# Graph attention: one adjacency buffer reloaded for each phase, four split buffers, eight row buffers

### What is the reference?

```python
def attention_layer(h, adj, W, a1, a2):          # per graph
    Wh = h @ W                                   # 2048 x 256
    f1, f2 = Wh @ a1, Wh @ a2
    e = leaky_relu(f1[:, None] + f2[None, :], 0.2)
    e = where(adj == 0, very_negative, e)
    return softmax(e, axis=-1) @ Wh

h = maximum(layernorm(x), 0)
x = x + attention_layer(h, adj, L0_W, L0_a)      # layer 0
h = maximum(layernorm(x), 0)
x = x + elu(attention_layer(h, adj, L1_W, L1_a)) # layer 1
```

### Which lines change?

`adj_t` loses its buffer for the second graph: it holds one graph, and each of its chunks is reloaded for the next phase's graph as soon as the present phase has made its last edge weights from it, so 64 chunk loads take the place of 32. The second graph's four chunks are no longer loaded before the first phase. `x_in` has eight buffers (XS) where it had four; in the opening the weights are therefore issued, and their extra columns made, after the eighth row tile and not the fourth. The split edge weights `g_hi` and `g_lo` have four buffers (GS) where they had two; the unsplit `g_full` keeps two (GF).

```diff
@@ -38,7 +38,6 @@
     def __init__(self, p, odd, layer, graph, parity):
         self.p, self.odd, self.layer, self.graph, self.parity = p, odd, layer, graph, parity
         self.prev = self.next = None
-        self.adj_after = None
         self.first = isinstance(p, int) and p == 0
 
 
@@ -54,8 +53,9 @@
     K2 = F // P
     FW = F + 2
     FV = F + 1
-    XS = 4
-    GS = 2
+    XS = 8
+    GF = 2
+    GS = 4
 
 
     TILE_AT = {1 + (6 * t) // 5: t for t in range(T)}
@@ -86,7 +86,7 @@
             return ctx.enter_context(nc.semaphore(name))
 
 
-        adj_t = sb("adj_t", [P, 2, NC, T, CH], U8)
+        adj_t = sb("adj_t", [P, NC, T, CH], U8)
         xres = sb("xres", [P, 2, T, F])
         x_in = sb("x_in", [P, XS, F])
         hrow = sb("hrow", [P, 2, F])
@@ -95,7 +95,7 @@
         v_hi = sb("v_hi", [P, T, FW], F32R)
         v_lo = sb("v_lo", [P, T, FW], F32R)
         beta_b = sb("beta_b", [P, N])
-        g_full = sb("g_full", [P, GS, 2, CH])
+        g_full = sb("g_full", [P, GF, 2, CH])
         g_hi = sb("g_hi", [P, GS, 2, CH], F32R)
         g_lo = sb("g_lo", [P, GS, 2, CH], F32R)
         wcat = sb("wcat", [P, 2, K2, FW])
@@ -206,7 +206,6 @@
             a, b = make(2 * r, 0, 1, r - 1), make(2 * r + 1, 1, 0, r + 1)
             a.prev, a.next, b.prev = make(2 * r - 1, 1, 0, r), b, a
             b.next = make(2 * r + 2, 0, 1, r)
-            a.adj_after = r + 1
             return [a, b]
 
         def closing():
@@ -312,10 +311,10 @@
 
         @block.gpsimd
         def _(pool):
-            def adj_load(graph, parity, c):
-                pool.dma_start(adj_t[:, parity, c, :, :], adj[graph, c, :, :, :]).then_inc(adj_loaded[c], 16)
-
-            adj_load(0, 0, 0)
+            def adj_load(graph, c):
+                pool.dma_start(adj_t[:, c, :, :], adj[graph, c, :, :, :]).then_inc(adj_loaded[c], 16)
+
+            adj_load(0, 0)
             nc.gpsimd.memset(ones[:], 1.0)
             nc.gpsimd.memset(minus_half[:], -0.5)
             nc.gpsimd.memset(eps[:], EPS)
@@ -344,18 +343,15 @@
                 for s in range(STEPS):
                     if ph.next is not None and s in TILE_AT:
                         tile_rstd(ph.next.p, TILE_AT[s])
-                    if ph.adj_after is not None and s in FREED_AT:
+                    if ph.next is not None and s in FREED_AT:
                         c = FREED_AT[s]
                         pool.wait_ge(g_made, COLS * ph.p + T * c + T)
-                        adj_load(ph.adj_after, ph.parity, c)
+                        adj_load(ph.next.graph, c)
 
             for t in range(T):
                 tile_rstd(0, t)
                 if t % 4 == 3 and t // 4 + 1 < NC:
-                    adj_load(0, 0, t // 4 + 1)
-            for c in range(NC):
-                pool.wait_ge(adj_loaded[c], 16)
-                adj_load(1, 1, c)
+                    adj_load(0, t // 4 + 1)
             program(pool, phase)
 
 
@@ -365,15 +361,15 @@
 
                 m, i = kt // 2, kt % 2
                 if kt == 0:
-                    dve.wait_ge(adj_loaded[c], 16 * (ph.graph + 1))
+                    dve.wait_ge(adj_loaded[c], 16 * (ph.p + 1))
                     dve.wait_ge(beta_in_012 if c < NC - 1 else beta_in_3, 16 * (ph.p + 1))
                     dve.wait_ge(factors_made, ph.p + 1)
                 if i == 0:
 
-                    wait(dve, g_lo_made, STEPS * ph.p + NQ * c + m - GS + 1)
+                    wait(dve, g_lo_made, STEPS * ph.p + NQ * c + m - GF + 1)
                 nc.vector.scalar_tensor_tensor(
-                    out=g_full[:, m % GS, i, :], in0=beta_b[:, CH * c:CH * c + CH],
-                    scalar=r_col[:, ph.odd, kt:kt + 1], in1=adj_t[:, ph.parity, c, kt, :], op0=ALU.max, op1=ALU.mult).then_inc(g_made, 1)
+                    out=g_full[:, m % GF, i, :], in0=beta_b[:, CH * c:CH * c + CH],
+                    scalar=r_col[:, ph.odd, kt:kt + 1], in1=adj_t[:, c, kt, :], op0=ALU.max, op1=ALU.mult).then_inc(g_made, 1)
 
             def edge_weights_ahead(ph, s, i):
 
@@ -386,7 +382,7 @@
                 k = STEPS * ph.p + s
                 dve.wait_ge(g_hi_made, k + 1)
                 wait(dve, pair_done, k - GS + 1)
-                nc.vector.tensor_tensor(g_lo[:, s % GS, :, :], g_full[:, s % GS, :, :],
+                nc.vector.tensor_tensor(g_lo[:, s % GS, :, :], g_full[:, s % GF, :, :],
                                         g_hi[:, s % GS, :, :].bitcast(F32), ALU.subtract).then_inc(g_lo_made, 1)
 
             def rows_ready(ph, t):
@@ -620,7 +616,7 @@
                 k = STEPS * ph.p + s
                 act.wait_ge(g_made, 2 * k + 2)
                 wait(act, pair_done, k - GS + 1)
-                nc.scalar.activation(g_hi[:, s % GS, :, :], g_full[:, s % GS, :, :], ACT.Copy).then_inc(g_hi_made, 1)
+                nc.scalar.activation(g_hi[:, s % GS, :, :], g_full[:, s % GF, :, :], ACT.Copy).then_inc(g_hi_made, 1)
 
             def edge_high_ahead(ph, s):
                 if s + 1 < STEPS:
```

### What does the profiler show before the change?

How to read it: one execution, slowest core, us unless ns; L and a number is a source line. 1 busy time by engine, 2 the same in 40 slices (tenths; PEclk the granted TensorE clock), 3 DMA queues, 4 the chain that set the end, 5 groups by cost and what they waited for, 6 DMA issues and landing times.

```text
span 2032.0 us, 44116 instructions
## 1 busy us (share of the span) xinstructions
PE 1844.5 (91%) x13952; PEld 1770.4 (87%) x13952; DVE 1723.9 (85%) x2883; ACT 1259.1 (62%) x3057; POOL 637.7 (31%) x1066
## 2 busy tenths in 40 slices
PE   3279999999998999899998999989999899999997
PEld 2279999999998999888998989979899898999997
DVE  1078989989897998789987898878989789898997
ACT  2355666667575665667655676556856567566754
POOL 2142342505243150432405234142432415244000
PEclk8689999999999999999998999989999899999999
DMA  7850101453024510326012440124401254000100
GB/s 107 110 105 12 64 1 38 66 75 76 1 52 65 89 49 17 59 43 115 22 33 46 57 98 23 34 47 58 105 12 42 45 67 101 2 22 11 43 22 32
DMA packets 63026, 104.84 MB, mean 52 GB/s; under 512 B 4416, under 2 KB 54336, under 8 KB 58688
## 3 DMA queue, kind: packets, MB, share of 16 engines
q0 software_dynamic: 4608, 33.56, 16.6%
q1 hardware_dynamic: 58176, 68.30, 10.5%
HBM read 185.60 MB, written 16.91 MB: 100 GB/s over the span
## 4 chain that ended last, share of the span: by engine, by line
PE 66%; DVE 14%; DMA 8%; issue 7%; ACT 2%; POOL 1%; DVEq 1%; SPq 0%; ACTq 0%; POOLq 0%
PE acc L761 18%; PE acc L763 18%; PE acc L762 18%; PE ps_w L723 10%; DVE g_lo L389 6%; DMA x_in<-in_x 6%; DVE g_full L374 5%; PE ps_h L711 2%; ACT g_hi L623 1%; DMA beta_b<-beta_rows 1%; DMA g_full<-in_L_gnn_a 1%; DVE expy L476 1%; DVE stat L401 1%; DVE v_lo L432 1%; DMA beta_rows<-beta_r 0%
## 5 line engine op out<-in xcount | busy, mean ns | idle before, releaser
L761 PE MATMUL acc<-v_hi,g_hi 128*128 128x258 f32 x4096 | 1214.8, 297 | 124.7 <-DVE g_lo L389 111.4
L763 PE MATMUL acc<-v_hi,g_lo 128*128 128x258 f32 x4096 | 1168.0, 285 | 0.0
L762 PE MATMUL acc<-v_lo,g_hi 128*128 128x258 f32 x4096 | 1166.3, 285 | 0.0
L623 ACT ACTIVATE g_hi<-g_full 128x1024 fp32r<-128x1024 f32 x512 | 541.9, 1058 | 658.6 <-PE acc L763 564.8
L761 PEld LDWEIGHTS acc<-v_hi,g_hi 128*128 128x128 f32 x4096 | 784.3, 191 | 150.6 <-DVE g_lo L389 101.9
L374 DVE SCALAR_TENSOR_TENSOR g_full<-beta_b,r_col,adj_t 128x512 f32<-128x512 f32 x1024 | 738.7, 743 | 105.6 <-DMA x_in<-in_x 54.9
L762 PEld LDWEIGHTS acc<-v_lo,g_hi 128*128 128x128 f32 x4096 | 785.7, 192 | 2.2
L763 PEld LDWEIGHTS acc<-v_hi,g_lo 128*128 128x128 f32 x4096 | 783.8, 191 | 0.0
L389 DVE TENSOR_TENSOR g_lo<-g_full,g_hi 128x1024 fp32r<-128x1024 f32 x512 | 625.0, 1221 | 102.3 <-ACT g_hi L623 95.9
L334 POOL TENSOR_TENSOR vareps<-moment,eps 128x1 f32<-128x1 f32 x256 | 120.7, 472 | 939.6 <-DVE moment L407 933.3
L723 PE MATMUL ps_w<-wcat,hcol 128*128 128x258 f32 x960 | 249.0, 381 | 0.0
(11 more groups left out here) (60 smaller groups left out, 1155.4 us busy)
## 6 DMA issues: line engine op xcount, KB each, us to landing
adj_t<-in_adj POOLq DMA_DIRECT2D x32, 1024.0 KB, 14.1
x_in<-in_x SPq DMA_DIRECT2D x128, 128.0 KB, 2.6
xres<-in_x SPq DMA_DIRECT2D x32, 512.0 KB, 9.8
out_x<-xres SPq DMA_DIRECT2D x32, 512.0 KB, 3.0
beta_b<-beta_rows SPq DMA_DIRECT2D x16, 768.0 KB, 4.6
beta_b<-beta_rows SPq DMA_DIRECT2D x16, 256.0 KB, 3.9
wcat<-in_L_gnn_W SPq DMA_DIRECT2D x2, 256.0 KB, 13.3
g_full<-in_L_gnn_a SPq DMA_DIRECT2D x2, 256.0 KB, 14.1
```

Source lines behind the costliest of these rows:

```text
L623: nc.scalar.activation(g_hi[:, s % GS, :, :], g_full[:, s % GS, :, :], ACT.Copy).then_inc(g_hi_made, 1)
L761: nc.tensor.matmul(acc[t][:, 0:FW], hi, v_hi[:, kt, :], start=(kt == 0), stop=False)
L762: nc.tensor.matmul(acc[t][:, 0:FW], hi, v_lo[:, kt, :], start=False, stop=False)
L763: ins = nc.tensor.matmul(acc[t][:, 0:FW], lo, v_hi[:, kt, :], start=False, stop=(kt == T - 1))
```

### What were the times without the change?

| what the profile of before shows | value |
|---|---|
| profiled execution | 2034.09 us, span 2032.0 us |
| TensorE matmul, weight load busy | 1844.5 us (91%), 1770.4 us (87%) |
| VectorE, ScalarE, GpSimd busy | 1723.9 us (85%), 1259.1 us (62%), 637.7 us (31%) |
| mean granted TensorE clock | 0.965 |
| software queue (adjacency) | 33.56 MB written, 16.6% of 16 engines |
| HBM read, written | 185.60 MB, 16.91 MB |
| chain that ended last | PE 66%, DVE 14%, DMA 8%, issue 7% |
| issue to landing, median | adjacency chunk 14.1 us, x tile 2.6 us, first part of beta 4.6 us |

### What was expected?

The prediction took TensorE to bound an undisturbed phase and summed 2034 - 97 (stalls) - 35 (opening) - 5 (split buffers) + 8 (collisions) = 1905 us, with 1872 to 1945 us at 8 chances in 10.

### What happened to the run time?

Run time went down by 2.5%.

The changed kernel takes 1982.38 us (median of four runs, 1981.61 to 1984.56), beside 2033.43 us for the kernel before: a ratio of 0.9754, 95% interval 0.9737 to 0.9771. It is faster by about 51 us; 1905 us had been forecast, with 1872 to 1945 us as the range.

What follows compares the result with a forecast made beforehand.

Steps and rivals of the forecast that it cites:

- a side term of 35 us: In the opening: 25 us saved on waits for x rows and 10 us on the broadcast of beta.
- the main term of 97 us: In the phases: stalls for loads of x go, seven stretches at 13.8 us each, lost clock included.
- TensorE as the limit: In an undisturbed phase TensorE bounds the time: busy 118.67 of 120 us at clock 1.00, with 921 instructions.
- seven stalled stretches: Besides the opening, VectorE waits for loads of x in some seven stretches, 111.6 us in all with the opening.
- the 13.8 us: Cost per stalled stretch: 106 fewer TensorE instructions (815 against 921 in 120 us), at the undisturbed rate.
- That eight row buffers end the stalls: In phases loading x, eight buffers ask for tiles some 33 us ahead, covering a 14.1 us adjacency chunk; 97 us saved.
- 8 us for collisions: Over all phases: doubled adjacency traffic, queue 0 from 16.6% to about 33%, costs 8 us of the gain.
- The feared delay of the beta broadcast: Strongest opposing case: added loads delay beta some 10 us in each of 15 phases, giving 2045 us; slower had chance 0.03.
- 25 us for the rows: In the opening: three x waits stand on the chain; 25 us was taken as the saving there.
- 10 us for beta: In the opening: beta's broadcast takes 15.19 us where 4.6 is usual; moving the second graph's chunks saves 10 us.
- the second term: The opening's beta part: 10 us saved on its broadcast once the second graph's chunks load in the first phase.
- Four split buffers: In the phases: ScalarE and VectorE run further ahead of TensorE, smoothing a few waits for low halves; 5 us saved.

### Why was the prediction right in direction and wrong in size?

**The measured outcome and its main cause.** The change saves 51 us, and 42.0 us of it lie ahead of the first attention matmul, which starts at 69.70 us where it started at 111.70 us. With four row buffers put back alone that matmul starts at 93.01 us: 18.7 us come from the second graph's adjacency leaving the opening, 23.3 us from eight row buffers and the later issue of the weights that goes with them. In the 16 phases after it the gain is only about 9 us. The stalls for rows of x that the change was expected to end are still there: the change moves them and adds one. So the forecast of a gain came true mainly through the opening, a side term of 35 us in its sum, and not through the stalls, the main term of 97 us. With the last adjacency chunk issued four steps into the next phase, behind the first row tiles, and nothing else altered, the kernel takes 1922.22 us, 60 us less.

**What bounds an undisturbed phase.** The prediction took TensorE as the limit there. The traces bear that out for most of a phase: with the last chunk held back, TensorE is busy 110.91 us of the 115 us from 1100 to 1215 us, a phase that loads no x, at a granted clock of 1.00, and its wait for the low halves falls from 104.3 to 40.2 us over the whole kernel. The end of a phase stays mainly VectorE's own chain, as it said; in one place of the changed kernel the store and the broadcast of beta stand on that chain too, for 5.8 us.

**How many stalls there were.** The prediction counted seven stalled stretches besides the opening at 13.8 us each, 97 us. The trace before has five, in phases of 128.0 to 129.7 us where the undisturbed ones of the same part take 116.4 to 116.8 us: about 12.3 us each, 61 us. Of the 111.6 us of waits for x, the eight in front of the row statistics (56.7 us) all lie in the opening, which had a term of its own. Of the seven in front of edge weights (54.9 us) five are these stalls, 9.6 to 10.6 us each; the other two are only 2.5 and 2.4 us. The price was too high as well: the 13.8 us came from a comparison with one stretch in which TensorE gets 921 instructions through, and six stretches of 120 us without a stall further on have 885 to 890. The waits should have been split by stretch and length first. Even a right count would have left the main miss, which is the next step.

**That eight row buffers end the stalls.** This is the step that failed. It reasoned that a tile asked for seven tiles ahead has some 33 us and so outlasts a chunk's 14 us. In the middle of a phase that is right: with four buffers put back the kernel takes 2066.81 us and VectorE stops twice in each phase that loads x, with eight once. At the start of a phase no tile is ahead. SyncE issues the first x tile only behind the rest of beta, which waits for the last edge weight of the phase before; the same event frees the last adjacency chunk, which the change now reloads in every phase. In one such place the chunk is issued at 1019.76 us and the first tile at 1020.12 us, 0.36 us later; the tile stands on the chain of waits for 14.08 us. Before the change, the phase ahead of one that loads x had no adjacency load at all, so no chunk was in flight when these tiles were issued. Six phases now take 127.3 us where phases that load no x take 115.2 us. Of the 97 us expected nothing came: five phases that were stalled before are 7.8 us shorter together, and a sixth is 11.3 us longer.

**What the added traffic costs.** The prediction took back 8 us for collisions, since the queue has room (34.0% of the engines' time, as forecast) and each chunk has 24 steps until its use. Both are true and neither was the question: what mattered was which other transfer is issued at the moment a chunk comes free. The collision costs 60 us: without it, with the last chunk held back, the kernel takes 1922.22 us and not 1982.38 us. The feared delay of the beta broadcast did not come: 4.3 us median after, 4.6 us before.

**The opening.** The prediction gave 25 us for the rows and 10 us for beta; the runs show 23.3 and 18.7 us. The mechanism was right and the second term was half the size: the store of the beta rows, ahead of the broadcast, had also been slow beside the second graph's chunks (9.62 us on the chain before, 1.36 us in the changed kernel with four row buffers, where these chunks are gone from the opening), and it was left out of the sum.

**Four split buffers.** The prediction counted 5 us. With two put back alone the kernel takes 1992.34 us, so they are worth 10 us: 1.1 us in each phase without a stall and 0.4 us in one with it.

**Why a tile behind a chunk takes as long as the chunk.** In the stretch 1015 to 1040 us of the changed kernel queue 0 moves one chunk in 144 packets, whose time is 42.1% of 16 engines, and queue 1 moves the tiles and the rest of beta in 1354 packets in 19.2%:

```profile
q0 software_dynamic: 144, 1.05, 42.1%
q1 hardware_dynamic: 1354, 1.57, 19.2%
...
adj_t<-in_adj POOLq DMA_DIRECT2D x1, 1024.0 KB, 14.2
x_in<-in_x SPq DMA_DIRECT2D x8, 128.0 KB, 13.1
beta_b<-beta_rows SPq DMA_DIRECT2D x1, 256.0 KB, 3.6
```

A packet of the chunk takes 1.17 us (0.421 x 16 x 25 / 144), one of queue 1 0.057 us (0.192 x 16 x 25 / 1354). The two queues take turns, packet by packet. The rest of beta, issued at 1019.14 us, has landed by 1022.8 us; from there to 1031 us the chunk gets 97 packets through and the tiles 98 (queue, packets, MB, share):

```profile
q0 software_dynamic: 97, 0.79, 91.5%
q1 hardware_dynamic: 98, 0.10, 4.5%
```

Behind the chunk, from 1033 to 1034.3 us, queue 1 gets 507 through. An estimate from these: a tile has 128 rows of 1 KB, eight packets for each of 16 engines; it needs eight turns of about 1.2 us, 9.8 us, and the chunk itself has only nine packets for each engine (144 / 16). Counted from 1022.8 us that ends at 1032.6 us, about when the chunk is through; the tile landed at 1034.20 us, 14.08 us after its issue. The Trainium skill (DMA: Bandwidth & Descriptors, Queues, rings and completion order) says that each DMA engine takes turns between its queues and changes only at the end of a packet. The 97 and 98 packets agree with turns; whether a packet that the profile counts is what that page calls a packet, no run here shows. No run varies the packets either, so the size of the delay is an estimate and not shown by an experiment.

### What carries over to other kernels?

Before you free a buffer for an added load, look up what else the same event releases: two transfers that wait for one semaphore value start together, and the small one that is needed at once then takes as long as the large one that isn't needed for many steps. Look ahead through more buffers only helps where requests are already ahead; at the start of a stage, order the issues so that the urgent transfer goes first (here worth 60 us, more than the whole change). And split waits by stretch and length before multiplying their number by a cost: here half of the total lay in the opening, and two of the seven that were counted were short.

### What did the runs show of the hardware?

The adjacency's long loads, converted to bytes on the way, delay short plain loads far more than their share of the engines suggests, and the moment of issue decides: the median x tile went from 2.6 to 12.2 us to landing when queue 0's share rose from 16.6% to 34.0%, and it is 3.1 us with the last chunk held back, at the same number of chunks and a share of 35.0%.

A stall of TensorE also cost clock after it ended. Here are busy time and instructions of each engine, the granted clock, the DMA share and GB/s, in three stretches of the changed kernel, before, in and just behind one stall:

```profile
1000.00:1018.00 18.00, 17.59 (x142) 17.07 (x141) 16.49 (x28) 11.37 (x23) 0.00 (x0) 1.00 0.25 61
1020.00:1038.00 18.00, 6.94 (x53) 6.40 (x52) 7.45 (x13) 7.04 (x15) 0.68 (x2) 0.81 0.83 136
1038.00:1042.00 4.00, 4.00 (x23) 4.00 (x23) 4.00 (x8) 1.96 (x4) 3.77 (x5) 0.58 0.00 0
```

The clock is at the upper of its two levels (2.4 GHz) in the first stretch. Then TensorE waits 11.1 us, until 1037.59 us. In the last stretch it is busy all the time at a mean granted clock of 0.58, most of it at the lower level (1.2 GHz): its matmuls start 0.21 us apart up to 1041.19 us and 0.12 us apart from 1041.50 us on. It gets 23 through in 4 us, where the first stretch has 142 in 18 us, 31.6 in 4 us. That adds about 1 us to the wait, an estimate from these counts. Set against the same phases with the chunk held back, the stalled ones are 9.8 us longer (127.3 against 117.5 us on average).
